# A graph network's row gathers: some columns of each chunk move from GpSimd's indirect DMAs to single-row DMAs of SP's and ACT's queues

## The diff under test

SP's queue, and in three stages ACT's too, fetch the last one column (even chunks) or two columns (odd chunks) of a chunk as 128 DMAs of one row each; POOL's gather ends that many columns earlier. SP does so from chunk 5 of the first stage and in all chunks of the others (not in the last chunk of stages 1 and 3); ACT from chunk 10 of the first stage, from chunk 9 of the third, in all chunks of the second, and not in the fourth. That is 52, 78, 61 and 39 columns. The node numbers of these columns come in as a further input; DVE multiplies them once by the row's bytes (256 and 288), and the products go to DRAM as `offset_sum` and `offset_softmax`. A stage loads them into one partition; the queue's engine reads 32 of them at a time into registers and uses each as the byte address of a row, source and target seen as bytes. DVE (in the fourth stage PE) waits for the rows of each queue on semaphores of its own. All blocks are built with `no_gpsimd_drain=True`.

```diff
+NEAR, NEAR3 = 10, 9
+BY = (1, 2)
+SLOTS = 4
+LOADS = 32
...
+def number_row(queue, ch, i):
+
+
+    return (SLOTS * ch + 2 * queue + i) * P
+
+
+def near_column(eng, kind, nc, number, out, table, sem):
+
+
+    width = out.shape[1]
+    flat = table.rearrange("n f -> (n f)").bitcast(U8)
+    rows = out.bitcast(U8)
+    for q in range(0, P, LOADS):
+        _, at = nc.values_load_multi_w_load_instructions(number[:, q:q + LOADS], engines=[kind], min_val=0,
+                                                         max_val=(NPAD - 1) * 4 * width, skip_runtime_bounds_check_because=IN_RANGE)
+        for k in range(LOADS):
+            eng.dma_start(rows[q + k:q + k + 1, :], flat[ds(at[k], 4 * width)].unsqueeze(0)).then_inc(sem, 16)
+
+
+def sp_column(sp, nc, number, out, table, sem):
+    near_column(sp, mybir.EngineType.SP, nc, number, out, table, sem)
+
+
+def act_column(act, nc, number, out, table, sem):
+    near_column(act, mybir.EngineType.Activation, nc, number, out, table, sem)
+
+
+def columns_of(ch, first):
+
+
+    return BY[ch % 2] if first <= ch < CHUNKS - 1 else 0
+
+
+def columns_before(ch, ring, first):
+
+
+    return sum(columns_of(n, first) for n in range(ch % ring, ch + 1, ring))
+
+
+def gather_ring(pool, ch, ring, rows, table, src, cols, s_rows, s_tail):
 
 
     k = ch % ring
-    for u in range(STEP):
+    for u in range(cols):
         sem = s_rows[k] if ch < CHUNKS - 1 else s_tail[u // TAIL]
         pool.indirect_dma_start(out=rows[:, k, u, :], out_offset=None, in_=table,
                                 in_offset=bass.IndirectOffsetOnAxis(ap=src[:, ch * STEP + u:ch * STEP + u + 1], axis=0)
...
     for ch in range(CHUNKS - 1):
         sp.wait_ge(s_scan, ch + 1)
         sp.dma_start(store[:, ch * STEP:(ch + 1) * STEP, :], rows[:, ch % ring, :, :]).then_inc(s_out[ch % ring], 16)
+        fetch(ch)
...
+            sp.dma_start(t.offset[:, 1, :], io["near"]).then_inc(s_number, 16)
+            sp.wait_ge(s_offset, 2)
+            for n, name in enumerate(("offset_sum", "offset_softmax")):
+                sp.dma_start(dram[name].rearrange("(n p) -> n p", p=P), t.offset[:, n, :]).then_inc(s_offsets, 16)
...
+            def load_near(n):
+                if n < CHUNKS - 1:
+                    sp.dma_start(t.near[:, 0, n % 2, :], dram["offset_sum"][number_row(0, n, 0):number_row(0, n, 2)].unsqueeze(0)
+                                 ).then_inc(s_near[n % 2], 16)
+
+            sp.wait_ge(s_offsets, 32)
+            for n in (RAW, RAW + 1):
+                load_near(n)
+            sp.wait_ge(s_store, 16 * PARTS)
+
+            def fetch(ch):
+
+                n = ch + RING - 2
+                if RAW <= n < CHUNKS - 1:
+                    k = n % RING
+                    sp.wait_ge(s_near[n % 2], 16 * ((n - RAW) // 2 + 1))
+                    if n >= RING:
+                        sp.wait_ge(s_out[k], 16 * (n // RING))
+                        sp.wait_ge(s_scan, n - RING + 2)
+                    for i in range(columns_of(n, RAW)):
+                        sp_column(sp, nc, t.near[:, 0, n % 2, i * P:(i + 1) * P], rows[:, k, STEP - 1 - i, :], dram["table0"], s_by_sp[k])
+                    load_near(n + 2)
+
+            store_ring(sp, RING, rows, store, s_scan, s_column, s_out, fetch)
 
         @block.gpsimd
         def _(pool):
...
-                gather_ring(pool, ch, RING, rows, io["x"] if ch < RAW else dram["table0"], t.src, s_rows, s_tail)
+                cols = STEP - columns_of(ch, RAW) - columns_of(ch, NEAR)
+                gather_ring(pool, ch, RING, rows, io["x"] if ch < RAW else dram["table0"], t.src, cols, s_rows, s_tail)
...
+            dve.wait_ge(s_number, 16)
+            nc.vector.tensor_single_scalar(t.offset[:, 0, :], t.offset[:, 1, :], 8, ALU.logical_shift_left).then_inc(s_offset, 1)
+            dve.wait_ge(s_offset, 1)
+            nc.vector.tensor_scalar(t.offset[:, 1, :], t.offset[:, 1, :], float(4 * ATT), None, ALU.mult).then_inc(s_offset, 1)
...
-                dve.wait_ge(s_rows[k], 16 * STEP * (ch // RING + 1))
+                by_sp, by_act = columns_before(ch, RING, RAW), columns_before(ch, RING, NEAR)
+                dve.wait_ge(s_rows[k], 16 * (STEP * (ch // RING + 1) - by_sp - by_act))
+                if ch >= RAW:
+                    dve.wait_ge(s_by_sp[k], 16 * P * by_sp)
+                if ch >= NEAR:
+                    dve.wait_ge(s_by_act[k], 16 * P * by_act)
...
+                n = ch + 3
+                if NEAR <= n < CHUNKS - 1:
+
+                    act.wait_ge(s_near[2 + n % 2], 16 * ((n - NEAR) // 2 + 1))
+                    act.wait_ge(s_store, 16 * PARTS)
+                    act.wait_ge(s_out[n % RING], 16 * (n // RING))
+                    act.wait_ge(s_scan, n - RING + 2)
+                    for i in range(columns_of(n, NEAR)):
+                        act_column(act, nc, t.near[:, 1, n % 2, i * P:(i + 1) * P],
+                                   rows[:, n % RING, STEP - columns_of(n, RAW) - 1 - i, :], dram["table0"], s_by_act[n % RING])
+                    load_near(n + 2)
...
             sp.dma_start(src[:, :], io["src"][:, 0:COLS]).then_inc(s_src, 16)
-            store_ring(sp, RING3, rows, store, s_scan, s_column, s_out)
+            sp.dma_start(near[:, :], dram["offset_sum"].unsqueeze(0)).then_inc(s_near, 16)
+            sp.wait_ge(s_near, 16)
+
+            def fetch(ch):
+
+                n = ch + RING3 - 1
+                if n < CHUNKS - 1:
+                    k = n % RING3
+                    if n >= RING3:
+                        sp.wait_ge(s_out[k], 16 * (n // RING3))
+                        sp.wait_ge(s_scan, n - RING3 + 2)
+                    for i in range(columns_of(n, 0)):
+                        sp_column(sp, nc, near[:, number_row(0, n, i):number_row(0, n, i + 1)], rows[:, k, STEP - 1 - i, :], table, s_by_sp[k])
+
+            for ch in range(1 - RING3, 0):
+                fetch(ch)
+            store_ring(sp, RING3, rows, store, s_scan, s_column, s_out, fetch)
...
-                gather_ring(pool, ch, RING3, rows, table, src, s_rows, s_tail)
+                cols = STEP - columns_of(ch, 0) - columns_of(ch, NEAR3)
+                gather_ring(pool, ch, RING3, rows, table, src, cols, s_rows, s_tail)
...
+            act.wait_ge(s_near, 16)
+            for n in range(NEAR3, CHUNKS - 1):
+
+                act.wait_ge(s_out[n % RING3], 16 * (n // RING3))
+                act.wait_ge(s_scan, n - RING3 + 2)
+                for i in range(columns_of(n, NEAR3)):
+                    act_column(act, nc, near[:, number_row(1, n, i):number_row(1, n, i + 1)],
+                               rows[:, n % RING3, STEP - columns_of(n, 0) - 1 - i, :], table, s_by_act[n % RING3])
...
+            sp.dma_start(near[:, :], dram["offset_softmax"].unsqueeze(0)).then_inc(s_near, 16)
+            sp.wait_ge(s_near, 16)
+
+            def fetch(ch, h):
+                for i in range(BY[h]):
+                    sp_column(sp, nc, near[:, ds(number_row(0, ch, i), P)], rows[:, h, STEP - 1 - i, :], dram["table1"], s_by_sp[h][i])
+
+            for h in range(2):
+                fetch(h, h)
...
                 if not last:
                     sp.dma_start(idx[:, h, :], io["src"][:, ds((ch + 2) * STEP, STEP)]).then_inc(s_idx[h], 16)
                     sp.dma_start(attr[:, h, :, :], io["e16"][:, ds((ch + 2) * 8, 8), :]).then_inc(s_attr[h], 16)
+                    fetch(ch + 2, h)
...
-                    gather_chunk(pool, nc, h, dram["table1"], idx, rows, ATT, s_rows[h])
+                    gather_chunk(pool, nc, h, dram["table1"], idx, rows, ATT, STEP - 2 * BY[h], s_rows[h])
...
-                dve.wait_ge(s_rows[h], (c + 1) * 16 * STEP)
+                dve.wait_ge(s_rows[h], (c + 1) * 16 * (STEP - 2 * BY[h]))
+                for i in range(BY[h]):
+                    dve.wait_ge(s_by_sp[h][i], (c + 1) * 16 * P)
+                    dve.wait_ge(s_by_act[h][i], (c + 1) * 16 * P)
...
+            def fetch(ch, h):
+                for i in range(BY[h]):
+                    act_column(act, nc, near[:, ds(number_row(1, ch, i), P)], rows[:, h, STEP - BY[h] - 1 - i, :], dram["table1"],
+                               s_by_act[h][i])
+
+            fetch(0, 0)
...
+                    act.wait_ge(s_scan, ch + 2)
+                    act.sem_inc(s_pass, 1)
+                    fetch(ch + 1, 1 - h)
...
                 sp.dma_start(idx[:, h, :], io["src"][:, ds(ch * STEP, STEP)]).then_inc(s_idx[h], 16)
+                sp.dma_start(near[:, h, :], dram["offset_sum"][ds(number_row(0, ch, 0), 2 * P)].unsqueeze(0)).then_inc(s_number[h], 16)
...
+            def fetch(h):
+                for i in range(BY[h]):
+                    sp_column(sp, nc, near[:, h, i * P:(i + 1) * P], rows[:, h, STEP - 1 - i, :], dram["table3"], s_by_sp[h][i])
+
+            for h in range(2):
+                sp.wait_ge(s_number[h], 16)
+                fetch(h)
...
+                    sp.wait_ge(s_number[h], 16 * (c + 2))
```

(78 more changed lines are left out.)

## The computation

```python
x = layernorm(x + L0(x, src, dst))   # segment_sum(x[src] * w, dst), w from the degrees
x = layernorm(x + L1(x, edge_attr_16))  # h = x @ W; scores of h[src], dst, edge; segment softmax; sum of h[src] * attn
x = layernorm(x + L2(x))             # segment_sum(x[src], dst) @ W, batch norm, relu
x = layernorm(x + L3(x, edge_attr_64))  # (msg[src] + msg[dst]) * edge_attr * mlp(edge_scalars), @ W_kv, segment softmax
```

## Where the time went without the edit

| | |
|---|---|
| time, median of 3 | 9471.82 us (9470.17 to 9471.85) |
| profiled execution | 9483.97 us, span 9482.1 us |
| POOL busy | 6958.5 us (73%) |
| DVE busy | 4904.6 us (52%) |
| PE / PEld busy | 2707.8 / 1896.9 us |
| ACT busy | 938.4 us (10%) |
| stage 1, POOL's gathers | from 5.4 us, last start at 2111.7 us |
| stage 2, gathers | from 2401.9 us, last exponentials at 4493.3 us |
| stage 3, gathers | from 4710.0 us, last start at 6789.0 us |
| stage 4, gathers | last start at 9212.7 us |
| 7300 to 8700 us (stage 4) | DVE busy 1262.37 us, POOL 1058.95 us |
| one register move on SP's queue | 29 ns |
| DMA, all queues | 944.46 MB, 371,642 packets |

### Its profile

One profiled execution on the slowest core, in us unless ns is written; L12 is line 12 of the kernel. 1 busy time (PEld: TensorE's weight loads), 2 busy tenths in 40 slices (PEclk: granted clock), 3 DMA queues, 4 the chain that ended last, 5 costly groups with the idle time before them and its releaser, 6 DMA issues. The chain is left out here.

```text
span 9482.1 us, 63828 instructions
## 1 busy us (share of the span) xinstructions
PE 2707.8 (29%) x14951; PEld 1896.9 (20%) x14951; DVE 4904.6 (52%) x13853; ACT 938.4 (10%) x1711; POOL 6958.5 (73%) x7263
## 2 busy tenths in 40 slices
PE   5533211001000000000199400000034666666661
PEld 4422111001000000000033100000023444444441
DVE  9999654122233333333611111111258989889884
ACT  5200000000000000000177300000010000000000
POOL 7777777777777777777577777777767777777764
PEclk9999999996555555555599755555566777777775
DMA  1244332331222222222266411111234333333321
GB/s 46 67 162 166 131 103 85 122 110 53 57 68 65 66 61 68 68 68 63 94 230 223 147 49 50 53 53 53 67 88 149 138 138 138 135 132 134 134 99 54
DMA packets 371642, 944.46 MB, mean 100 GB/s; under 512 B 145975, under 2 KB 166587, under 8 KB 344056
## 3 DMA queue, kind: packets, MB, share of 16 engines
q0 software_dynamic: 232128, 246.24, 11.3%
q1 hardware_dynamic: 66232, 354.52, 9.8%
q10 hardware_dynamic: 73088, 341.95, 9.4%
HBM read 503.53 MB, written 438.68 MB: 99 GB/s over the span
## 5 line engine op out<-in xcount | busy, mean ns | idle before, releaser
L580 POOL DMA_INDIRECT edges_rows<-table,edges_idx x3328 | 3153.4, 948 | 1017.8 <-issue 1016.0
L270 POOL DMA_INDIRECT edges_rows<-x,edges_src x1664 | 1573.1, 945 | 533.7 <-issue 506.9
L270 POOL DMA_INDIRECT first_rows<-table,first_src x1344 | 1290.8, 960 | 409.6 <-issue 409.6
L283 DVE TENSOR_TENSOR_SCAN edges_rows<-edges_keep,edges_rows 128x64 f32<-128x64 f32 x1600 | 385.9, 323 | 1632.7 <-DMA edges_rows<-x,edges_src 1632.7
L637 DVE TENSOR_TENSOR_SCAN edges_at<-edges_factors,edges_at 128x64 f32<-128x64 f32 x3432 | 844.4, 326 | 0.0
L283 DVE TENSOR_TENSOR_SCAN first_rows<-first_flags,first_rows 128x64 f32<-128x64 f32 x1600 | 385.8, 323 | 620.6 <-DMA first_rows<-table,first_src 315.2
L1080 DVE TENSOR_TENSOR edges_delta<-edges_rows,edges_at 128x256 f32<-128x256 f32 x26 | 11.3, 435 | 1308.1 <-DMA edges_rows<-table,edges_idx 1308.1
L1134 PE MATMUL edges_score<-edges_w_edge,edges_attr 128*128 128x32 f32 x416 | 93.9, 402 | 2000.4 <-DMA edges_attr<-in_e 2000.4
L1710 PE MATMUL edges_turned<-g_ident,edges_rows 128*128 128x128 f32 x1664 | 499.5, 391 | 486.2 <-DMA edges_rows<-table,edges_idx 386.8
L154 PE MATMUL first_count<-first_oh_lo,first_oh_hi 128*98 128x128 bf16 x3328 | 404.2, 314 | 805.9 <-DVE first_oh_lo L128 805.9
L752 PE MATMUL carry_ps<-g_ident,carry_both 128*68 128x128 f32 (+1 forms) x10 | 3.0, 422 | 2146.8 <-DVE carry_rpk L698 2146.8
(11 more groups left out here) (298 smaller groups left out, 6039.2 us busy)
## 6 DMA issues: line engine op xcount, KB each, us to landing
run_softmax<-edges_run SPq DMA_DIRECT2D x52, 2304.0 KB
at_dst<-first_zeros ACTq DMA_DIRECT2D x26, 4224.0 KB
edges_at<-at_dst ACTq DMA_DIRECT2D x26, 4224.0 KB
edges_rows<-table,edges_idx POOLq DMA_INDIRECT x3328, 2.4
edges_attr<-in_e ACTq DMA_DIRECT2D x26, 2048.0 KB
weight<-edges_weight ACTq DMA_DIRECT2D x26, 2048.0 KB, 7.7
edges_weight<-weight SPq DMA_DIRECT2D x26, 2048.0 KB
run_sum<-first_rows SPq DMA_DIRECT2D x25, 2048.0 KB, 7.4
```

The costliest lines, as they stand in the source:

```text
L270: pool.indirect_dma_start(out=rows[:, k, u, :], out_offset=None, in_=table, in_offset=bass.IndirectOffsetOnAxis(ap=src[:, ch * STEP + u:ch ...
L283: last = nc.vector.tensor_tensor_scan(out=line, data0=keep, data1=line, initial=rows[:, (ch - 1) % ring, STEP - 1, f:f + 1] if ch else 0.0 ...
L580: pool.indirect_dma_start(out=rows[:, slot, u, 0:width], out_offset=None, in_=table, in_offset=bass.IndirectOffsetOnAxis(ap=idx[:, slot, u ...
```

## On the chip

The kernel now needs 9.3% more time.

The kernel with the change takes 10351.77 us (median, 10346.62 to 10359.4) against 9470.99 us: 1.0931 times the time of before, 95% interval 1.0912 to 1.095. It is 881 us slower, where 272 us less were forecast, and lies outside the range of 9,140 to 9,500 us.

What follows compares the result with a forecast made beforehand. POOL's back-to-back gathers at 1.25 us were taken to bound all four edge stages. From 9472 us, minus 288 for 230 columns, minus 10 for drains, plus 25 for waits, came about 9,200 us, range 9,140 to 9,500.

Steps and rivals of the forecast that it cites:

- The bound and the amount: All four edge stages: POOL's back-to-back gathers at 1.25 us set the time; 230 columns fewer save 288 us.
- The drains: Leaving out the POOL drains at block ends adds perhaps 10 us of gain.
- The price of a row: Single-row DMA on SP's or ACT's queue: 0.30 to 0.40 us including a 0.029 us register instruction; 0.40 us allowed.
- SP just fits: SP's queue: 192 rows a chunk in about 76 us allow 0.40 us a row, against an estimated 0.30 to 0.40.
- ACT's chain in the second stage: Rows issued only after the previous chunk's exponentials; a pair takes 384 x 0.35 + 16 = 150 us, against POOL's 152.5.
- The way to the other side: Rows at 0.44 us: stages one, three, four lose about 300 us, the second 320; near 10,100 us; slower had chance 0.21.

## Afterwards

### Why the prediction was wrong

**The bound and the amount: right.** It was said that POOL's gathers, back to back at 1.25 us, set the time of all four edge stages, and that each column taken away gives 1.25 us. With one column per queue and chunk, 154 columns less, the kernel took 9281.69 us against 9487.32: 206 us less. The columns at 1.25 us would be 193, and the drains, left out alone, gave 19: 212 together.

**The drains: right in kind, too small.** About 10 us were taken for leaving them out; alone it gave 19 us (ratio 0.9981, 0.9971 to 0.999).

**The price of a row: a term left out, and this is the step that failed.** It was put at 0.30 to 0.40 us, 0.35 for ACT, from the pitch of two DMAs on SP's queue and one register instruction of 0.029 us. That part was judged well: between two address reads a row took 0.34 us (101.56 us for 256 rows, less seven reads of 2.1 us), of which the issue is 0.228 us. Left out was the reading of addresses from memory into registers, 2.1 us for every 32 rows, and 5 to 7 us for some of them. For SP's 384 rows a pair these are 12 reads, at least 25 us. With them a row cost SP 0.397 us in the quiet stretches, 0.483 us early in the third stage, and ACT 0.42 to 0.44 us. The early third stage, SP's queue: start, duration; 256 and 128 rows.

```profile
5472.96 123.70 SPq L288 DMA_DIRECT2D edges_rows<-x  x256
...
5603.87 61.62 SPq L288 DMA_DIRECT2D edges_rows<-x  x128
```

Of the first 256 issues there, some 35 took over 0.3 us, 26 us together; the median was 0.228 us as elsewhere.

**"SP just fits": wrong, for the work around the rows was put at nothing.** One and a half columns a chunk need 384 rows a pair. At 0.397 us they are 152 us, already the whole of POOL's 152.5 in the second stage; and around them come the first address read of each fetch, some 6 us, stores and loads. SP's pair was 167 us in the second stage when ACT fetched nothing, 199 us early in the third (5472.96 to 5672.13), and 183 us in the fourth, where SP's own order adds waits: for the matmuls, and up to 17.7 us for the small load of the next addresses behind a store. Before, a pair took about 160 us. SP issues and reads one thing after the other; POOL, DVE and PE then wait for what it brings.

**ACT's chain in the second stage: the mechanism was right, the size was not.** It was said that ACT issues the rows of a chunk only after the exponentials of the one before, so that a pair costs 384 rows and a fixed part: 384 x 0.35 + 16 = 150 us. Measured were 163.9 + 24.2 = 188.1 us: 29.5 us more for the rows, which cost 0.427 us each, and 8 us more around them. With ACT's columns given back to POOL the second stage fell by 276 us and the fourth, where ACT had none, did not move.

**The way to the other side: right in its mechanism, and near in size partly by luck.** A row at 0.44 us was said to give about 10,100 us, by 300 us lost in the first, third and fourth stage together and 320 in the second. Measured were 10,352 us: 526 and 350 us. The 0.44 us were put together from a longer pitch and two register instructions; it was the address reads that brought the row near it. This side had a chance of 0.21. The numbers of the kernel before left no room between cost and budget, 0.40 us allowed and 0.30 to 0.40 estimated, and should have made it the likelier case.

**The main cause of the measured outcome:** the one and a half columns that SP and ACT fetch row by row take those engines 165 to 199 us a pair of chunks, where POOL took 160 us for the whole pair before. The number that shows it is the reversal: with one column per queue instead of one and two by turns, and nothing else changed, the ratio to the kernel before goes from 1.0931 (1.0912 to 1.095) to 0.9783 (0.9767 to 0.98), and POOL's waits for other engines' loads and stores all but vanish. With the rows' addresses fixed in the program, which takes out the address reads and moves but no DMA, and fetches other rows than the right ones, the kernel took 9678.62 us: 673 us less than with the change. It was still 191 us above the kernel before: 112 and 182 us lost in the first and second stage, 42 and 57 gained in the third and fourth. In the second stage that is a queue of rows behind the issue: both engines' rows went by at about 0.42 us for one of each, and the last was usable 19 us after its issue. In the first stage ACT's rows got no cheaper at all (0.498 us each against 0.485). So the engine's own time is shown as the limit where SP fetches alone; where both fetch, how the loss divides between their time and that shared queue is open.

The Trainium skill ("DMA: Bandwidth & Descriptors", section "Issuing engines are not separate DMA queues") says that DMAs started on several engines interleave on the same DMA engines, and that more issuers save only the time to initiate them, which is usually small beside the DMA. With the first half the trace with fixed addresses agrees: rows of both queues followed one another with a median gap of 2 ns. For rows of 256 and 288 bytes the second half does not hold: the initiation, 0.397 us a row with its address, was larger than the 0.21 us at which the rows went by. The section "Latency and other measured facts" of the same page gives about 600 ns as the floor of a `tensor_load`; here one of 32 values took at least 2.02 us, so a sum with the page's floor would have been an estimate about 1.5 us short on each.

### What to carry to other kernels

When work moves to an engine that only issues, count the whole loop for one item, with the reading of its address into a register, and compare it with the budget of the tightest stage; a DMA's pitch alone is not its price. A helper engine loaded beyond that budget becomes the bottleneck itself: here 230 columns off POOL cost 881 us, and 154, two thirds of them, gained 206. Fetches placed on an engine's single stream also hold up every load, store or activation behind them, so look at what each stage needs from that engine between two fetches.

### What the runs showed of the hardware

- A register read of 32 values took 2.02 to 2.13 us as a rule on SP and up to 7.8 us; 66 of the 76 on SP that took over 4 us came at the start of a fetch (6.5 us between the load ahead and the first row).
- Single-row DMAs of SP and of ACT seem to pass one place, not two: with fixed addresses, issued every 0.331 and 0.362 us, 499 of them went by in 105.3 us, 0.21 us each, with a median gap of 2 ns and a backlog of up to 23 us. With an issue every 0.397 and 0.42 us the median gap was 93 ns, and ACT's rows kept up with their issue.
- The price of the same row on SP varied between 0.383 and 0.483 us. The median issue stayed at 0.225 to 0.228 us; what varied was the number of single long ones, 84 of over 1 us in the third stage (110 us together) and none in the second. What causes them was not tried.
